# Context and x exchange roles in the first stage of a cross-attention and expert kernel

## The chip, the core and the metric

The kernel runs on one core of a Trainium2 chip. Times are device microseconds (us) of one execution. The core has TensorE (PE; its weight loads are shown as PEld), VectorE (DVE), ScalarE (ACT), GpSimd (POOL) and SyncE (SP), which here only issues DMAs. The engines run side by side; each takes its own instructions in order and waits for the others by semaphores.

## The reference

A block with cross attention and a mixture of experts, eight batches of 512 tokens with 1024 features. Only the beginning of the attention is touched by the change:

```
kv_c   = ctx @ W_kvc                 # [512, 256] a batch
k_rope = rope(kv_c @ W_kr)           # [512, 64], rotary keys
q_c    = layernorm(x) @ W_dq         # [512, 384]
good   = (k_ids <= seg) & (k_ids >= seg - 8)     # mask of the scores
...                                  # queries, keys, values, softmax, W_o
...                                  # router, top 8 of 32 experts, silu(gate) * up, down
```

Everything is float32. The kernel splits each operand of a product into a high part (rounded to the type that TensorE takes at speed) and a low part (the rest), and forms hi*hi + hi*lo + lo*hi: three matmuls where one product is meant.

## The kernel before

Four stages follow each other with a barrier of all engines between them: `compress` (the lines above, for every batch), `attend`, `project_and_route`, `run_experts`. Only `compress` (L104) is changed.

It keeps the weights W_dq, W_kvc and W_kr in SBUF as high and low parts and takes one batch in each trip of `trips` (L161): six in a loop, two written out. For a batch, x and the context lie as [128 tokens, 4, 1024] in the buffers `raw[0]` and `raw[1]`. A product wants the features on the partitions, so TensorE transposes them in 16 groups of four 128x128 blocks, eight for each operand (`transpose`, L301), into four PSUM banks `tp`. ScalarE copies a bank as the high part of `xT` (`evacuate`, L239), VectorE subtracts it from the bank as the low part (`evacuate`, L386; all low parts carry the line of the helper, L67) and frees the bank. The products go into three banks `prod`: three of W_dq (the compressed x, `qc`), two of W_kvc (the compressed context, `kvc`), each of 24 matmuls, and one of W_kr on `kvc` with 6. ScalarE and VectorE split them the same way, with a semaphore `prod_done` per product, which SP waits for to store them. x is normalised before it is transposed: VectorE takes `moments` (L362), ScalarE the root (`deviation`, L235), VectorE `normalise` (L378), and TensorE's first transposition of x waits for `xn_ok`. The rotary product is turned by four copies of ScalarE and three operations of VectorE. Beside all this ScalarE and VectorE make the mask of a batch, which GpSimd's queue stores.

The order is written out by hand for each engine, and the trips are interleaved: TensorE does product 0 of x, four groups of context transposes, product 1, four groups, product 2, then the two products of the context with the groups of the next batch's x between and behind them, then the rotary product. SP issues all loads and stores of the stage but the mask's in one order, so a wait in its queue holds all that stand behind it. ScalarE's queue brings the segment ids and the keys. GpSimd's queue, once the ids are there, blanks two rows of outputs and fills the routing table of a later stage.

A part of the weights' raw copies borrows buffers that are written later: W_dq those of `qc`, W_kvc that of the context (`wkvc_raw`, L134), W_kr one of the rotary buffers. `w_lo` counts the weights that are split; SP loads the first context when it has reached 3 (L186).

Of the kernel before, what the change touches and what calls it, by code (L numbers as in the profile page):

```python
# [103 lines left out]
def compress(nc, x, ctx_in, itok, W_dq, W_kvc, W_kr, ident_in, cos_in, sin_in, keys_in, pads_in, qcT, kvcT, krT, masks,  # L104
# [4 lines left out]
    CTX_FIRST, X_FIRST = 4, 5  # L109
    with ExitStack() as ctx:  # L110
# [3 lines left out]
        raw = [mem.sb("x_raw", [P, LT, D]), mem.sb("ctx_raw", [P, LT, D])]  # L114
# [3 lines left out]
        xT = [[mem.sb(f"{n}T_{s}", [P, DC, L], F32R) for s in ("hi", "lo")] for n in ("x", "ctx")]  # L118
# [15 lines left out]
        wkvc_raw = raw[1][:, 0:KVC * DC // D, :].rearrange("p t d -> p (t d)").rearrange("p (c n) -> p c n", n=KVC)  # L134
        wkr_raw = swapped[:, 0:KVCC * 2 * R].rearrange("p (c n) -> p c n", c=KVCC)

        pieces = [([a[:, h * half_w:(h + 1) * half_w, :] for a in wdq], wdq_raw[h]) for h in range(2)]
        pieces += [([a[:] for a in wkvc], wkvc_raw), ([a[:] for a in wkr], wkr_raw)]

        ident_in_ok, consts_in, w_in = mem.sem("ident_in"), mem.sem("consts_in"), [mem.sem(f"{n}_in") for n in ("wdq0", "wdq1", "wkvc", "wkr")]  # L140
# [28 lines left out]
        def _(sp):  # L169
            def load_x(start):  # L170
                for t in range(LT):
                    sp.dma_start(raw[0][:, t:t + 1, :], tokens(x, start + t * P, 1)).then_inc(x_in[t], 16)

            for h in range(2):
                sp.dma_start(wdq_raw[h], W_dq.rearrange("(h c p) n -> h p c n", p=P, h=2)[h]).then_inc(w_in[h], 16)
            sp.dma_start(ident[:], ident_in).then_inc(ident_in_ok, 16)
            load_x(0)
            sp.dma_start(wkvc_raw, W_kvc.rearrange("(c p) n -> p c n", p=P)).then_inc(w_in[2], 16)
# [7 lines left out]
            sp.wait_ge(w_lo, 3)  # L186
            sp.dma_start(raw[1][:], tokens(ctx_in, 0)).then_inc(ctx_loaded, 16)
            sp.wait_ge(tp_ok, DC)
            load_x(L)

            def trip(b, ahead):
                nxt = sp.snap(b * L + L) if ahead == 2 else b * L + L
                if ahead:
                    sp.wait_ge(tp_ok, b * NT + NT)
                    sp.sem_inc(carry, 1)
                    sp.dma_start(raw[1][:], tokens(ctx_in, nxt)).then_inc(ctx_loaded, 16)

                for done, dram, parts, sem in ((QCC, qcT, qc, qc_stored), (QCC + KVCC, kvcT, kvc, stored), (NM, krT, kr, stored)):
                    if done == NM and ahead == 2:
                        later = sp.snap(b * L + 2 * L)  # L200
                        sp.wait_ge(tp_ok, b * NT + NT + DC)
                        sp.sem_inc(carry, 1)
                        load_x(later)
                    if done == NM:
                        sp.wait_ge(qc_stored, b * 32 + 32)
                        sp.sem_inc(qc_free, 1)
                    sp.wait_ge(prod_done, b * NM + done + PB)
                    for s in range(2):
                        sp.dma_start(dram[s][b], parts[s][:].bitcast(F32)).then_inc(sem, 16)
                sp.wait_ge(stored, b * 64 + 64)  # L210
                sp.sem_inc(out_free, 1)

# [19 lines left out]
        def _(act):  # L232
# [23 lines left out]
            split(0)  # L256
            split(1)
            deviation(0)
            split(2)
            split(3)  # L260
            for n in range(DC):
                evacuate(0, n)
            act.wait_ge(ids_ok, 2)

            def trip(b, ahead):
                def product(m, dst):
                    act.wait_ge(prod_ok, b * NM + m + 1)
                    if m in (0, QCC):
                        act.wait_ge(qc_free if m == 0 else out_free, b + 1)
                    act.activation(dst, prod[m % PB][:], ACT.Copy).then_inc(prod_hi, 1)  # L270

                product(0, qc[0][:, 0, :])
# [6 lines left out]
                if ahead:  # L279
                    deviation(b + 1)  # L280
# [1475 lines left out]
```

## Time and profile before

| | |
|---|---|
| median of 3 runs | 6745.62 us (6744.23 to 6748.0) |
| the profiled execution | 6744.73 us, of it span 6742.9 us |
| PE busy | 6562.7 us, 97% of the span |
| DVE, ACT, POOL busy | 52%, 38%, 31% |
| granted clock of TensorE | 0.99 on the mean |
| first stage | to 355.85 us, when the next stage's first load is issued |

A timeline row gives the start in us from the span's start, the duration, the engine, the line, the operation, what it writes and reads, how many were merged (x...), and in brackets how long the engine was idle before and what ended that. An engine with a q (SPq, ACTq) is its queue that issues DMAs; what it shows is the issue, not the transfer.

### The profile page before, as it was taken

Reading aid. Unit: us, or ns where it says so; the run is one execution under the profiler, and the core shown is the slowest. Engines: PE = TensorE matmul, PEld = TensorE weight load, DVE = VectorE, ACT = ScalarE, POOL = GpSimd, SP = SyncE. Lnnn points to the kernel's source line nnn. Section 1 sums busy time; section 2 is a strip of 40 time slices with the busy share of each in tenths; the row PEclk is TensorE's granted clock in tenths of the full one; section 3 lists DMA queues with packets and bytes.
Section 4 is the critical chain, followed back from the end, with each engine's and each line's share of the span. In section 5 each row is a group of like instructions: output and inputs, shape, how many; then the busy total and the mean of one; then the engine's idle time right before and its main releaser. Section 6 shows DMA issues by size and latency. Waiting matters only on the chain.

```text
span 6742.9 us, 117013 instructions
## 1 busy us (share of the span) xinstructions
PE 6562.7 (97%) x33628; PEld 5808.4 (86%) x33629; DVE 3518.8 (52%) x6639; ACT 2590.3 (38%) x4522; POOL 2085.7 (31%) x1999
## 2 busy tenths in 40 slices
PE   7989999999999899997999999999999999999999
PEld 6768888888888688886999999999999999999998
DVE  5657777777777643343444444444444444444443
ACT  3456666666666522222223232322223223332322
POOL 0010000100100023333445454444545545554553
PEclk9999999999999999998999999999999999999999
DMA  6442222122212233332545454555546545554553
GB/s 211 183 159 96 82 96 74 69 96 82 82 61 84 101 119 102 105 109 97 123 109 137 109 137 110 128 119 125 122 109 153 122 109 137 138 137 109 128 118 71
DMA packets 526342, 768.83 MB, mean 114 GB/s; under 512 B 217024, under 2 KB 352321, under 8 KB 526146
## 3 DMA queue, kind: packets, MB, share of 16 engines
q1 hardware_dynamic: 253218, 473.89, 20.8%
q0 software_dynamic: 110016, 292.17, 19.9%
q10 hardware_dynamic: 163040, 1.95, 1.4%
q8 instruction: 33, 0.54, 0.0%
q14 instruction: 35, 0.29, 0.0%
HBM read 527.10 MB, written 250.09 MB: 115 GB/s over the span
## 4 chain that ended last, share of the span: by engine, by line
PE 52%; DMA 0%; issue 0%; ACTq 0%; POOL 0%; DVE 0%; SPq 0%; ACT 0%; DVEq 0%; POOLq 0%
PE d_gate L61 6%; PE d_up L61 6%; PE d_gate L60 6%; PE d_gate L62 6%; PE d_up L60 6%; PE d_up L62 6%; PE d_yps L62 6%; PE d_yps L61 6%; PE d_yps L60 6%; PE d_hturn L1582 1%; DMA d_raw<-in_L_ffn_down_proj 0%; DMA out_rows<-d_y,d_slots 0%; ACTq L1505 0%; POOL d_x L1454 0%; DMA d_x<-x1n,d_rows 0%
## 5 line engine op out<-in xcount | busy, mean ns | idle before, releaser
L1454 POOL DMA_INDIRECT d_x<-x1n,d_rows x1088 | 1105.6, 1016 | 357.7 <-issue 346.7
L1464 POOL DMA_INDIRECT out_rows<-d_y,d_slots x272 | 478.5, 1759 | 1440.6 <-issue 1045.1
L60 PE MATMUL d_gate<-d_w_hi,d_xT_hi 128*128 128x384 f32 x2176 | 759.3, 349 | 44.2 <-DVE d_xT_lo L67 43.2
L61 PE MATMUL d_gate<-d_w_lo,d_xT_hi 128*128 128x384 f32 x2176 | 739.1, 340 | 0.0
L61 PE MATMUL d_up<-d_w_lo,d_xT_hi 128*128 128x384 f32 x2176 | 737.1, 339 | 0.0
L62 PE MATMUL d_gate<-d_w_hi,d_xT_lo 128*128 128x384 f32 x2176 | 736.5, 338 | 0.0
L60 PE MATMUL d_up<-d_w_hi,d_xT_hi 128*128 128x384 f32 x2176 | 735.2, 338 | 0.0
L62 PE MATMUL d_up<-d_w_hi,d_xT_lo 128*128 128x384 f32 x2176 | 734.9, 338 | 0.0
L1513 ACT ACTIVATE d_xT_hi<-d_turned 128x512 fp32r<-128x512 f32 x544 | 313.9, 624 | 944.8 <-PE d_up L62 835.4
L60 PE MATMUL d_yps<-d_w_hi,d_hT_hi 128*128 128x512 f32 x1632 | 644.3, 395 | 2.1 <-DVE d_hT_lo L67 2.1
L62 PE MATMUL d_yps<-d_w_hi,d_hT_lo 128*128 128x512 f32 x1632 | 645.1, 395 | 0.0
L61 PE MATMUL d_yps<-d_w_lo,d_hT_hi 128*128 128x512 f32 x1632 | 644.4, 395 | 0.0
L1679 DVE TENSOR_TENSOR d_inner<-d_silu,d_up 128x384 f32<-128x384 f32 x272 | 150.5, 553 | 904.6 <-PE d_up L62 798.0
L778 ACT ACTIVATE b_probs<-b_probs,b_nmax 128x512 f32<-128x512 f32 x512 | 371.0, 725 | 369.1 <-DVE b_nmax L847 367.2
L1538 ACT ACTIVATE d_silu<-d_gate 128x384 f32<-128x384 f32 x272 | 133.7, 492 | 962.7 <-PE d_gate L62 962.7
L1636 DVE STREAM_TRANSPOSE d_turned<-d_x 128x1024 f32<-128x1024 f32 x272 | 338.4, 1244 | 297.4 <-issue 279.8
L1650 DVE TENSOR_SCALAR d_y<-d_yps,d_slots 128x512 f32<-128x512 f32 x272 | 204.1, 750 | 541.5 <-PE d_yps L62 535.1
L60 PEld LDWEIGHTS d_gate<-d_w_hi,d_xT_hi 128*128 128x128 f32 x2176 | 411.2, 189 | 44.9 <-DVE d_xT_lo L67 41.7
L60 PE MATMUL c_acc<-c_wo_hi,c_oT_hi 128*128 128x512 f32 x1024 | 405.7, 396 | 22.4 <-DVE c_wo_lo L67 22.2
L1085 POOL DMA_INDIRECT table<-c_entry,c_slot x256 | 247.7, 967 | 552.7 <-DVE c_slot L1284 477.0
L847 DVE CUSTOM_DVE_ANT_0 b_probs<-b_scores,b_mask 128x512 f32<-128x512 f32 x512 | 350.7, 685 | 127.3 <-PE b_scores L693 124.5
L61 PEld LDWEIGHTS d_gate<-d_w_lo,d_xT_hi 128*128 128x128 f32 x2176 | 411.3, 189 | 0.0
(239 smaller groups left out, 14877.6 us busy)
## 6 DMA issues: line engine op xcount, KB each, us to landing
d_raw<-in_L_ffn_gate_proj SPq DMA_DIRECT2D x64, 768.0 KB, 5.8
d_raw<-in_L_ffn_up_proj SPq DMA_DIRECT2D x64, 768.0 KB, 6.4
d_raw<-in_L_ffn_down_proj SPq DMA_DIRECT2D x64, 768.0 KB
outT<-b_out SPq DMA_DIRECT2D x129, 256.0 KB, 2.0
c_raw<-outT SPq DMA_DIRECT2D x124, 256.0 KB, 5.0
b_qc_hi<-qcT_hi SPq DMA_DIRECT2D x32, 768.0 KB, 4.3
b_qc_lo<-qcT_lo SPq DMA_DIRECT2D x32, 768.0 KB, 5.8
d_tokens<-table ACTq DMA_DIRECT2D x1088, 0.5 KB
```

The source lines that it names most:

```text
L60: pe.matmul(out, lhsT_hi, rhs_hi, start=start, stop=False)
L61: pe.matmul(out, lhsT_hi, rhs_lo, start=False, stop=False)
L62: return pe.matmul(out, lhsT_lo, rhs_hi, start=False, stop=stop)
L778: act.activation(probs[i][:, t, :], probs[i][:, t, :], ACT.Exp, bias=nmax[:, i, t:t + 1], scale=-1.0, accum_out=rsum[:, i, t:t + 1]).then_ ...
L847: dve.tensor_tensor_reduce(probs[i][:, t, :], s_ps[t % SB][:], mask[odd][:, t, :], -SCALE, 3e38, ALU.add, ALU.min, nmax[:, i, t:t + 1]).th ...
L1085: pool.indirect_dma_start(table, bass.IndirectOffsetOnAxis(slot[i % 2][:, k:k + 1].bitcast(U32), 0), entry[i % 2][:, k, :], None).then_inc ...
L1454: pool.indirect_dma_start(xg[i % 2][:, n, :], None, x1n.rearrange("t (a d) -> (t a) d", a=QUARTERS), bass.IndirectOffsetOnAxis(rows[i][:, ...
L1464: pool.indirect_dma_start(out, bass.IndirectOffsetOnAxis(slots[i][:, 0:1].bitcast(U32), 0), y[i % 2][:], None, compute_op=ALU.add).then_in ...
L1513: act.activation(xT[0][:, half, :], turned[:, half, :], ACT.Copy).then_inc(x_hi, 1)
L1636: dve.transpose(turned[:].rearrange("p c (n q) -> p c n q", q=BLOCK), xg[i % 2][:].rearrange("p n (c j) -> p c n j", j=BLOCK)).then_inc(x_ ...
L1650: dve.tensor_scalar(y[i % 2][:, BANK:D], y_ps[1][:], slots[i][:, 1:2].bitcast(F32), None, ALU.mult).then_inc(y1_out, 1)
L1679: dve.tensor_tensor(inner[:], silu[:], u_ps[:, 0:M], ALU.mult).then_inc(inner_ok, 1)
```

## The change

In the first stage the context takes the place that x had, and x that of the context:

- The context is loaded first and transposed first; its two products come first in a trip, then the first product of x, the rotary product on the compressed context, and the other two of x. The rotary keys are so turned inside the trip, the mask is taken behind that, and the compressed x is stored last.
- x of the next batch is normalised at a trip's end, behind the transposes of the next context.
- The raw W_kvc moves from the context's buffer to `away` (the buffer of the mask's distances), and the first context load has no wait ahead of it. The loads of the weights are issued behind those of context and x, W_kvc in between.
- TensorE begins the first product with W_kvc alone split (`w_lo` 1) and waits for all four pieces ahead of the first product of x. The first product of each operand waits for its low parts chunk by chunk (`ready`), where one wait stood ahead of the product.
- SP loads the next context as the first thing of a trip, x behind the store of the compressed context, and waits at a trip's end for the stores of the compressed x.

```diff
-    CTX_FIRST, X_FIRST = 4, 5
+    X_FIRST, CTX_FIRST = 4, 3
+    C0, X0, KR, X1, X2 = 0, 2, 3, 4, 5
...
-        wkvc_raw = raw[1][:, 0:KVC * DC // D, :].rearrange("p t d -> p (t d)").rearrange("p (c n) -> p c n", n=KVC)
+        wkvc_raw = away[:].rearrange("p t q -> p (t q)").rearrange("p (c n) -> p c n", n=KVC)
...
@@ SP, trip @@
+                if ahead:
+                    sp.wait_ge(tp_ok, b * NT + DC)
+                    sp.sem_inc(carry, 1)
+                    sp.dma_start(raw[0][:], tokens(ctx_in, nxt)).then_inc(ctx_loaded, 16)
+                store(X0, kvcT, kvc, stored)
                 if ahead:
                     sp.wait_ge(tp_ok, b * NT + NT)
                     sp.sem_inc(carry, 1)
...
+                    load_x(nxt)
+                store(KR + 1, krT, kr, stored)
                 sp.wait_ge(stored, b * 64 + 64)
                 sp.sem_inc(out_free, 1)
+                store(NM, qcT, qc, qc_stored)
+                sp.wait_ge(qc_stored, b * 32 + 32)
+                sp.sem_inc(qc_free, 1)
...
@@ TensorE, trip @@
-                def product(m, w, rhs, cols, chunks):
+                def product(m, w, rhs, cols, chunks, ready=None):
                     pe.wait_ge(prod_done, b * NM + m + 1)
                     for c in range(chunks):
+                        if ready is not None:
+                            pe.wait_ge(tp_done, b * NT + ready + c + 1 + TPB)
...
-                pe.wait_ge(w_lo, len(pieces))
-                pe.wait_ge(tp_done, b * NT + DC + TPB)
-                compress_x(0)
-                for n in range(CTX_FIRST):
-                    transpose(b, DC + n)
-                compress_x(1)
-                for n in range(CTX_FIRST, DC):
-                    transpose(b, DC + n)
-                compress_x(2)
-                pe.wait_ge(tp_done, b * NT + NT + TPB)
-                compress_ctx(0)
+                pe.wait_ge(w_lo, 1)
+                compress_ctx(0)
+                for n in range(X_FIRST):
+                    transpose(b, DC + n)
+                compress_ctx(1)
+                for n in range(X_FIRST, DC):
+                    transpose(b, DC + n)
+                pe.wait_ge(w_lo, len(pieces))
+                compress_x(0, X0)
                 if ahead:
-                    for n in range(X_FIRST):
+                    for n in range(CTX_FIRST):
                         transpose(b + 1, n)
-                compress_ctx(1)
+                pe.wait_ge(prod_done, b * NM + X0 + PB)
+                product(KR, wkr, kvc, slice(0, P), KVCC)
+                compress_x(1, X1)
                 if ahead:
-                    for n in range(X_FIRST, DC):
+                    for n in range(CTX_FIRST, DC):
                         transpose(b + 1, n)
-                pe.wait_ge(prod_done, b * NM + QCC + KVCC + PB)
-                product(NM - 1, wkr, kvc, slice(0, P), KVCC)
+                compress_x(2, X2)
...
@@ VectorE, ahead of the trips @@
             split(0)
+            for n in range(DC):
+                evacuate(0, n)
+            moments(0)
             split(1)
-            moments(0)
-            normalise(0)
             split(2)
             split(3)
-            for n in range(DC):
-                evacuate(0, n)
+            normalise(0)
```

Three places in the order of the instructions show it. First SP's queue at the stage's start; `a_qc_hi` and `a_qc_lo` are the borrowed buffers that take the raw W_dq, `a_swapped` takes W_kr. Before:

```order
L175 DMA a_qc_hi<-in_L_xattn_W_dq 128x4x384
L175 DMA a_qc_lo<-in_L_xattn_W_dq 128x4x384
L176 DMA a_ident<-in_ident 128x128
L172 DMA a_x_raw<-in_x 128x1024 x4
L178 DMA a_ctx_raw<-in_L_xattn_W_kvc 128x8x256
L180 DMA a_swapped<-in_L_xattn_W_kr 128x2x64 x2
L182 DMA a_cos<-in_cos 128x512
L183 DMA a_sin<-in_sin 128x512
L187 DMA a_ctx_raw<-in_ctx 128x4x1024 [waits a_w_lo]
```

And after the change:

```order
L176 DMA a_ident<-in_ident 128x128
L177 DMA a_ctx_raw<-in_ctx 128x4x1024
L178 DMA a_away<-in_L_xattn_W_kvc 128x8x256
L174 DMA a_x_raw<-in_x 128x1024 x4
L181 DMA a_qc_hi<-in_L_xattn_W_dq 128x4x384
L181 DMA a_qc_lo<-in_L_xattn_W_dq 128x4x384
L183 DMA a_swapped<-in_L_xattn_W_kr 128x2x64 x2
L185 DMA a_cos<-in_cos 128x512
L186 DMA a_sin<-in_sin 128x512
```

The context's load lost its wait and went to the front, with W_kvc behind it; W_dq went from the front to behind x.

Second, SP's queue at the end of a trip of the loop, where the branch leads back to the trip's first wait. Before:

```order
L207 REGISTER_ALU [waits a_qc_stored]
L209 ISA [waits a_prod_done]
L209 DMA krT_hi<-a_kr_hi 128x512
L209 DMA krT_lo<-a_kr_lo 128x512
L210 ISA
L163 REGISTER_ALU [waits a_stored]
L163 COMPARE_AND_BRANCH
```

And after the change:

```order
L196 DMA krT_lo<-a_kr_lo 128x512
L208 ISA
L194 REGISTER_ALU [waits a_stored]
L196 ISA [waits a_prod_done]
L196 DMA qcT_hi<-a_qc_hi 128x1536
L196 DMA qcT_lo<-a_qc_lo 128x1536
L211 ISA
L165 REGISTER_ALU [waits a_qc_stored]
L165 COMPARE_AND_BRANCH
```

The stores of the compressed x and the wait for their landing now end the trip, ahead of the next trip's context load.

Third, TensorE at the head of the trip, where the first product begins (`a_prod0` is the first of the three product banks). Before:

```order
L329 ISA [waits a_w_lo]
L316 ISA [waits a_tp_done]
L60 MATMUL a_prod0<-a_xT_hi,a_wdq_hi 128x512 [waits a_prod_done]
L61 MATMUL a_prod0<-a_xT_lo,a_wdq_hi 128x512
L62 MATMUL a_prod0<-a_xT_hi,a_wdq_lo 128x512
L60 MATMUL a_prod0<-a_xT_hi,a_wdq_hi 128x512
```

And after the change:

```order
L316 ISA [waits a_w_lo]
L319 ISA [waits a_prod_done]
L60 MATMUL a_prod0<-a_ctxT_hi,a_wkvc_hi 128x512 [waits a_tp_done]
L61 MATMUL a_prod0<-a_ctxT_lo,a_wkvc_hi 128x512
L62 MATMUL a_prod0<-a_ctxT_hi,a_wkvc_lo 128x512
L319 REGISTER_ALU
L60 MATMUL a_prod0<-a_ctxT_hi,a_wkvc_hi 128x512 [waits a_tp_done]
```

The product is one of the context, and each chunk of three matmuls begins with a register step and a wait for `tp_done` of its own.

## Rows read from the trace of the kernel before

**Rows 1.** View of TensorE's waits, stretches 28:83, 83:312, 312:356 (total, times, longest).

```profile
PE a_tp L308 <- DVE a_x_raw L382: 30.4, 2, 29.2
...
PE a_tp L308 <- DVE a_x_raw L382: 7.5, 6, 1.3
PE a_prod L60 <- DVE a_kvc_lo L67: 0.9, 5, 0.2
...
PE a_prod L60 <- DVE a_kvc_lo L67: 1.4, 1, 1.4
```

**Rows 2.** Timeline of the start, all engines.

```profile
1.48 12.44 ACTq L234 DMA_DIRECT2D a_keys<-in_keys  x1
...
13.95 1.28 ACT L254 ACT_TABLE_LOAD   x1 [13.79 <-issue]
...
16.76 1.76 DVE L67 TENSOR_TENSOR a_wdq_lo<-a_qc_hi,a_wdq_hi 128x1536 fp32r<-128x1536 f32 x1 [16.62 <-ACT a_wdq_hi L254]
...
20.11 4.84 DVE L367 BATCH_NORM_STATS2 a_stats<-a_x_raw 128x6 f32<-128x512 f32 x8
...
22.84 0.84 POOL L223 DMA_DIRECT2D table<-in_pad_entries  x1
...
25.76 1.89 ACT L254 ACTIVATE a_wkvc_hi<-a_ctx_raw 128x2048 fp32r<-128x2048 f32 x1
...
28.99 2.29 DVE L67 TENSOR_TENSOR a_wkvc_lo<-a_ctx_raw,a_wkvc_hi 128x2048 fp32r<-128x2048 f32 x1
...
29.18 5.54 PE L308 MATMUL a_tp<-a_ident,a_x_raw 128*128 128x128 f32 x32 [29.18 <-DVE a_x_raw L382]
...
47.70 3.67 PE L308 MATMUL a_tp<-a_ident,a_ctx_raw 128*128 128x128 f32 x16 [5.43 <-DMA a_ctx_raw<-in_ctx]
```

**Rows 3.** DMA queues, stretches 8:14 and 31.5:40 (packets, MB, share of 16 engines).

```profile
q1 hardware_dynamic: 740, 2.21, 97.3%
q10 hardware_dynamic: 740, 0.00, 7.6%
...
q0 software_dynamic: 140, 0.56, 101.2%
q1 hardware_dynamic: 18, 0.07, 2.1%
```

**Rows 4.** Timeline of TensorE: second trip's start, last trip's start, last matmul.

```profile
82.92 0.49 PE L60 MATMUL a_prod<-a_xT_hi,a_wdq_hi 128*128 128x512 f32 x1
...
312.83 0.47 PE L60 MATMUL a_prod<-a_xT_hi,a_wdq_hi 128*128 128x512 f32 x1 [0.18 <-issue]
...
346.53 0.39 PE L62 MATMUL a_prod<-a_kvc_hi,a_wkr_lo 128*128 128x512 f32 x1
```

**Rows 5.** Timelines of ScalarE, VectorE and SP, last trip and stage's end.

```profile
333.01 0.60 ACT L270 ACTIVATE a_qc_hi<-a_prod 128x512 fp32r<-128x512 f32 x1 [4.64 <-PE a_prod L62]
...
333.64 0.69 DVE L67 TENSOR_TENSOR a_qc_lo<-a_prod,a_qc_hi 128x512 fp32r<-128x512 f32 x1 [2.99 <-ACT a_qc_hi L270]
...
334.74 0.43 SPq L209 DMA_DIRECT2D qcT_lo<-a_qc_lo  x1
...
352.08 0.69 DVE L67 TENSOR_TENSOR a_kr_lo<-a_turned,a_kr_hi 128x512 fp32r<-128x512 f32 x1 [0.69 <-ACT a_kr_hi L293]
...
355.85 0.40 SPq L560 DMA_DIRECT2D b_qr_raw<-in_L_xattn_W_qr  x1
```

**Rows 6.** Landing times: store at 334.74; all loads of the context's buffer.

```profile
qcT_lo<-a_qc_lo SPq DMA_DIRECT2D x1, 768.0 KB, 4.8
...
DMA to landing us min/median/max: 8.3/8.8/16.3
```

**Rows 7.** View by line, mask (times, shapes, count, busy us, mean ns).

```profile
L406 DVE TENSOR_SCALAR a_mask<-a_away 128x2048 bf16<-128x2048 f32 x8 | 9.7, 1218 | 0.0
```

**Rows 8.** Timeline of TensorE, from the third product of a trip to the fourth.

```profile
294.38 0.39 PE L62 MATMUL a_prod<-a_xT_hi,a_wdq_lo 128*128 128x512 f32 x1
...
294.61 0.39 PE L60 MATMUL a_prod<-a_ctxT_hi,a_wkvc_hi 128*128 128x512 f32 x1
```

More of the change, by code:

```diff
@@ L117, in compress @@
         wkr = [mem.sb(f"wkr_{s}", [P, KVCC, 2 * R], F32R) for s in ("hi", "lo")]
-        xT = [[mem.sb(f"{n}T_{s}", [P, DC, L], F32R) for s in ("hi", "lo")] for n in ("x", "ctx")]
+        xT = [[mem.sb(f"{n}T_{s}", [P, DC, L], F32R) for s in ("hi", "lo")] for n in ("ctx", "x")]
         qc = [mem.sb(f"qc_{s}", [P, QCC, L], F32R) for s in ("hi", "lo")]
@@ L171, in load_x @@
                 for t in range(LT):
-                    sp.dma_start(raw[0][:, t:t + 1, :], tokens(x, start + t * P, 1)).then_inc(x_in[t], 16)
+                    sp.dma_start(raw[1][:, t:t + 1, :], tokens(x, start + t * P, 1)).then_inc(x_in[t], 16)
+            sp.dma_start(ident[:], ident_in).then_inc(ident_in_ok, 16)
+            sp.dma_start(raw[0][:], tokens(ctx_in, 0)).then_inc(ctx_loaded, 16)
+            sp.dma_start(wkvc_raw, W_kvc.rearrange("(c p) n -> p c n", p=P)).then_inc(w_in[0], 16)
+            load_x(0)
             for h in range(2):
[L175 to L178, printed above, removed]
+                sp.dma_start(wdq_raw[h], W_dq.rearrange("(h c p) n -> h p c n", p=P, h=2)[h]).then_inc(w_in[1 + h], 16)
             for half in range(2):
@@ L185, in _, with store @@
                 sp.sem_inc(free, 1)
[L186 to L189, printed above, removed]
             def trip(b, ahead):
                 nxt = sp.snap(b * L + L) if ahead == 2 else b * L + L
+                def store(done, dram, parts, sem):
+                    sp.wait_ge(prod_done, b * NM + done + PB)
+                    for s in range(2):
+                        sp.dma_start(dram[s][b], parts[s][:].bitcast(F32)).then_inc(sem, 16)
+                if ahead:
[3 more added lines that the diff above has]
+                store(X0, kvcT, kvc, stored)
                 if ahead:
@@ L195, in trip @@
                     sp.sem_inc(carry, 1)
[L196 to L209, printed above, removed]
+                    load_x(nxt)
+                store(KR + 1, krT, kr, stored)
                 sp.wait_ge(stored, b * 64 + 64)
                 sp.sem_inc(out_free, 1)
+                store(NM, qcT, qc, qc_stored)
+                sp.wait_ge(qc_stored, b * 32 + 32)
+                sp.sem_inc(qc_free, 1)
             trips(sp, trip)
@@ L302, in transpose @@
                 if n == 0:
+                    pe.wait_ge(ctx_loaded, b * 16 + 16)
+                if n == DC:
                     pe.wait_ge(xn_ok, b * LT + LT)
[L304 to L305 removed]
                 pe.wait_ge(tp_done, b * NT + n + 1)
@@ L390, in _ @@
             split(0)
+            for n in range(DC):
+                evacuate(0, n)
+            moments(0)
             split(1)
-            moments(0)
-            normalise(0)
             split(2)
             split(3)
-            for n in range(DC):
-                evacuate(0, n)
+            normalise(0)
             dve.wait_ge(consts_in, 32)
@@ L442, in trip @@
                 dve.tensor_tensor(turned[:], turned[:], swapped[:], ALU.add).then_inc(turned_ok, 1)
-                dve.wait_ge(prod_hi, b * NM + NM)
+                penalties()
+                dve.wait_ge(prod_hi, b * NM + KR + 1)
                 low_part(dve, kr[1][:], turned[:], kr[0][:]).then_inc(prod_done, 1)
+                compressed(1, X1)
+                if ahead:
+                    for n in range(CTX_FIRST, DC):
+                        evacuate(b + 1, n)
+                    moments(b + 1)
+                    normalise(b + 1)
+                compressed(2, X2)
             trips(dve, trip)
```

85 lines of the change are left out of this document (37 added, 48 removed).

## The prediction

> **What bounds the kernel now.** I read the page first. Its table of engines and its clock row say that TensorE is the engine to look at: it is busy in all but three hundredths of the span, and the granted clock is nine tenths or more in every slice but one. Three of the four stages are not touched, so only TensorE's idle time in the first stage can be won, and that is what the view of waits was asked for, in three stretches [rows 1]. The reader is to see three things. In the first batch TensorE stands 29.2 us until x is normalised, and 1.2 us more for the second batch's x. In the six trips after it, 7.5 us go to the same wait (1.25 a trip) and 0.9 us to the low parts of the compressed context (0.15 a trip). In the last trip 1.4 us go to those low parts, with nothing left to do meanwhile.
>
> Then the timeline of the start, for what makes the first wait long [rows 2], the DMA view by queue [rows 3], the places where trips begin [rows 4], and the end of the stage with the landing times [rows 5, 6]. The second idle stretch of the start is in rows 2 as well: TensorE begins the context's transposes at 47.70, after 5.43 us of waiting for the context, whose load was only issued once the weights had left its buffer.
>
> **The start.** The context needs no normalisation, so its transposes now come first and the weights W_kvc get a buffer of their own. I follow the longest chain. ScalarE is held by its own DMA issue until 13.92 (1.48 + 12.44), as before. That issue waits for room in its queue, whose small packets go one for one with the load queue's (740 beside 740 [rows 3]); the load queue now brings larger packets first, so I add 1.5 us (bounds 0 and 4): 15.4. Then 1.3 for the table, 1.89 for the high parts of W_kvc, 0.1 to hand over: 18.7. VectorE's low parts, 2.29: 21.0. The first low part of a context chunk, 0.69 [rows 5]: 21.7. Four transpose groups wait for the freed banks; sixteen transposes after an idle stretch took 3.67, so they end at 25.4, and the last chunk's high and low parts (0.60 and 0.69, with 0.2 between) at 26.9. From the start of the moments to the first transpose of x before took 29.18 - 20.11 = 9.07; into that now fall the low parts of W_dq (20.11 - 16.76 = 3.35) and of W_kr (an eighth of the size of W_kvc: 0.3). So the transposes of x begin at 26.9 + 9.07 + 3.65 = 39.6.
>
> The product of the context that stands between costs nothing: it runs while VectorE does moments. The chunk waits matter only here. Its first chunks are ready, its last at 26.9, and it ends some 8 us before x is ready. So without chunk waits the first trip would come out the same.
>
> At 39.6 there remain eight transpose groups, four products, the rotary product and the eight groups of the next batch. Exactly that many remained at 47.70 before, where the transposes also began after an idle stretch. That remainder took 82.92 - 47.70 = 35.2 [rows 2, 4], with 1.2 of waiting for x and 0.2 for the low parts in it [rows 1]. Taking off these and adding 0.1 (below): 33.9. The second trip begins at 73.5 and not at 82.92: **9.4 us won**. Bounds: 7 with ScalarE held 4 us longer, 12 with no delay there and transposes at full clock.
>
> For this the loads must have landed. The load queue moved 2.21 MB in 6 us [rows 3], 0.37 MB a us. Up to W_kr it has 7.0 MB to bring, 19 us, so they are in by 22 to 25; the splits want W_dq at 27 and W_kr at 30. The cosines come later still, but VectorE asks for them only after normalising, at 39.
>
> **A trip.** Of 38.3 us ((312.83 - 82.92) / 6 [rows 4]) the idle part is 1.4. The wait for x: ahead of the moments VectorE loses the mask, 1.22 [rows 7], and gets one low part more, 0.69; TensorE has one transpose group more ahead of it (0.5, half the cold 0.92) and the loop's head, which shows 0.18 of issue [rows 4]. That is 1.2 of the 1.25, so the wait all but goes. What is late next is VectorE: the rotary chain from the rotary product to its low part takes 5.9 (346.92 to 352.77 [rows 4, 5]), and the product now behind it only 24 x 0.227 = 5.4. So that product's low part and the first of five transposed chunks come some 0.5 us later, and the fifth group waits for its bank: I charge 0.1 to 0.2 above what the fifth group cost before. The wait for the compressed context's low parts goes whole: a product and seven groups now stand between. Per trip 1.25 + 0.15 - 0.1 = 1.3, over six trips **7.8 us**. Bounds: 0.1 a trip if 0.6 of the wait stays and the rotary chain costs its whole 0.5, 1.4 if all idle time goes: 0.6 to 8.4.
>
> The chunk waits in the two first products of a trip are met long before they are reached. Seven more waits by two products by eight trips make 112. Between two products of the trip before stand register steps and two waits already met, and the first matmul starts 0.23 after the last one, as any other does [rows 8]: price 0, which I take. The other end is a wait that is met late, 0.2 [rows 1], 22 us in all.
>
> **The end.** The last product is now x's, whose operands are there: the 1.4 us go. After it came, in the rotary chain and its stores, 346.92 to 355.85 = 8.9 until the next stage's first load. Now: 0.05 + 0.60 ScalarE, 0.69 VectorE, then the store, whose second half is issued 0.41 after the low part ended (334.74 - 334.33) and lands 4.8 after that [rows 5, 6], and 0.3 for the barrier: 6.85. **2.1 us won**, 3.5 with the 1.4. Bounds 2.5 and 4.
>
> **Sum.** 9.4 + 7.8 + 1.4 + 2.1 = 20.7. The profiled execution took 6744.73; 6744.73 - 20.7 = 6724.0. The median of the runs, 6745.62, lies 0.9 above it: 6725. The bounds together: 10 to 24 us won.
>
> **Rivals.**
> - The table fill catches the weights. GpSimd's fill of the routing table is issued at 22.84, and while it runs the load queue got 18 packets to its 140 [rows 3]; the context's load under it took 16.3 us [rows 6]. The fill is still under way at 40 [rows 3]; I estimate its end at 42. If W_dq's second half or W_kr is queued when it begins, normalising waits for that end: the transposes of x begin at 42 + 0.7 for the split + 3.3 for normalising = 46.0, the start wins 3.0 and not 9.4, the time is 6731. For it: 2.1 MB more stand ahead of the weights. Against: the fill waits for the id load of ScalarE's queue, which the same loads delay.
> The Trainium skill, DMA: Bandwidth & Descriptors, section "Queues, rings and completion order", says that an engine takes turns between the queues it has work for, a whole packet at a time. The 740 beside 740 agree with it; the 18 beside 140 do not. By the rule this rival would cost a few us and be hidden, by the row it costs 6.4; I keep the row's price.
> - The reload of the context comes too late: **slower**. One queue, SP's, now waits for the stores of the low parts of the last product before it issues the next context load. That low part lies behind normalising, which by the above ends shortly before the next trip's first product (5.4), so 0.7 later is about 5.8 us into that trip; with 5.3 for the store (0.41 + 4.8 and 0.1) the load is issued at 11.1, and TensorE wants it after three products and eight groups, at 19.9. It covers 8.8 us. The loads took 8.3 to 8.8 with the mask's store beside them, which now lies elsewhere, so nothing is lost; at 9.4 it is 0.6 a trip. It turns the sign from 8.8 + 20.7 / 6 = 12.3 us on. At the 16.3 of the load under the table fill, 7.5 a trip, 45 in all: 6770.
> - The chunk waits cost 0.1 each, midway: 11 us, 6736, no change that shows. For it: a register step and a wait every 0.68 us. Against: rows 8.
> - The change does not shorten the stage, because the next stage waits for something else: its first load waits for all engines, and GpSimd's last mask store now ends before the last product. Only the 2.1 would be lost, 6727; it stays in the forecast.
>
> **How the numbers follow.** Forecast 0.74; weights caught 0.11; chunk waits or another loss of some 10 us 0.09; reload late 0.06. A measurement of this kernel tells 0.2%, 13.5 us, from no change: faster is below 6732.1. Of the forecast's 0.74 all but 0.01 is faster, of the weights caught 0.06, since that case lies on the border: faster 0.79, same 0.01 + 0.05 + 0.09 = 0.15, slower 0.06. The range runs from 6718, beyond the sum's bounds by a little, to 6737, which takes in weights caught and chunk waits.
>
> **What would show it.** Right: transposes of the context before 15 us, those of x near 40, the second trip's first product near 73, trips of 37.0, no wait for x over 0.3, no wait for the context's load, and 6.9 us from the last product to the next stage's first load. Wrong: a wait of VectorE for W_kr's or W_dq's high parts past 30 us (weights caught); a wait for the context in every trip (reload); gaps between chunks of a first product above those of the second (chunk waits).

## The result and the profile after

The changed kernel took 6718.84 us (median of 6 runs, 6718.03 to 6723.23) beside 6744.08 for the kernel before on the same chip: ratio 0.9963, 95% interval 0.9951 to 0.9975. That is 25 us won. The prediction said 6725 with a range from 6718 to 6737, so the time lies inside, near its lower end. The profiled execution took 6718.84 at a span of 6716.5.

Where the time came from is read at the four places at which the prediction put its terms. First TensorE's timeline of the changed kernel (start, duration, operation): the second trip's first product, the last trip's, and the last matmul of the stage.

```profile
68.34 0.39 PE L60 MATMUL a_prod<-a_ctxT_hi,a_wkvc_hi 128*128 128x512 f32 x1
...
290.96 0.39 PE L60 MATMUL a_prod<-a_ctxT_hi,a_wkvc_hi 128*128 128x512 f32 x1
...
322.86 0.39 PE L62 MATMUL a_prod<-a_xT_hi,a_wdq_lo 128*128 128x512 f32 x1
```

Then SP's queue at the stage's end: the last store's second half and the next stage's first load.

```profile
325.01 0.43 SPq L196 DMA_DIRECT2D qcT_lo<-a_qc_lo  x1
330.12 0.39 SPq L559 DMA_DIRECT2D b_qr_raw<-in_L_xattn_W_qr  x1
```

Against [rows 4, 5] these give the sum. The last matmul ends at 322.86 + 0.39 = 323.25; before, at 346.53 + 0.39 = 346.92.

| term | before, us | after, us | won | predicted |
|---|---|---|---|---|
| start, to the second trip | 82.92 | 68.34 | 14.58 | 9.4 |
| six trips (each) | 38.32 | 37.10 | 7.29 | 7.8 |
| last trip | 34.09 | 32.29 | 1.80 | 1.4 |
| tail, to the next stage's first load | 8.93 | 6.87 | 2.06 | 2.1 |
| sum (355.85 - 330.12) | | | 25.73 | 20.7 |

Three terms came out within about half a microsecond; the start was sized 5 us too small. What lies behind the next stage's first load is not touched by the change; it takes 6387.0 us of the span before and 6386.4 after. In the profiles of all the kernels below it lies between 6383.9 and 6390.8, so a difference of a few microseconds between two times is safer read at that load than in the time. TensorE's waits after (total, times, longest), in the first 84 us and then in the trips, answer to [rows 1]:

```profile
PE a_tp L308 <- DMA a_ctx_raw<-in_ctx: 10.1, 1, 10.1
PE a_tp L308 <- DVE a_x_raw L383: 8.0, 1, 8.0
PE a_tp L308 <- DVE a_ctxT_lo L67: 5.1, 2, 4.8
...
PE a_tp L308 <- DMA a_ctx_raw<-in_ctx: 4.3, 6, 0.8
PE a_tp L308 <- DVE a_ctxT_lo L67: 1.6, 6, 0.3
```

The reader is to see that the wait for x is gone from the trips, and that a new one stands there, 0.72 us a trip for the next context's load. The forecast had none. The timeline of the start, all engines:

```profile
1.44 9.22 ACTq L235 DMA_DIRECT2D a_keys<-in_keys  x1
...
10.10 3.65 PE L308 MATMUL a_tp<-a_ident,a_ctx_raw 128*128 128x128 f32 x16 [10.10 <-DMA a_ctx_raw<-in_ctx]
...
13.65 1.91 ACT L255 ACTIVATE a_wkvc_hi<-a_away 128x2048 fp32r<-128x2048 f32 x1 [1.67 <-DMA a_away<-in_L_xattn_W_kvc]
...
15.59 2.29 DVE L67 TENSOR_TENSOR a_wkvc_lo<-a_away,a_wkvc_hi 128x2048 fp32r<-128x2048 f32 x1 [15.45 <-ACT a_wkvc_hi L255]
...
23.49 4.83 DVE L368 BATCH_NORM_STATS2 a_stats<-a_x_raw 128x6 f32<-128x512 f32 x8
...
28.90 1.75 DVE L67 TENSOR_TENSOR a_wdq_lo<-a_qc_hi,a_wdq_hi 128x1536 fp32r<-128x1536 f32 x1
...
35.82 3.67 PE L308 MATMUL a_tp<-a_ident,a_x_raw 128*128 128x128 f32 x16 [7.98 <-DVE a_x_raw L383]
```

ScalarE leaves its DMA issue at 10.66 (1.44 + 9.22), not at the predicted 15.4, and then waits 1.67 us for W_kvc to land. From there the chain runs much as worked out: from moments to x's transposes 12.33 us (35.82 - 23.49; 9.07 + 3.65 = 12.72 predicted), from these to the second trip 32.5 (33.9 predicted).

### The profile page after: what moved, and what is told of

Same layout as the page of the kernel before. It is cut to its first block, busy times and chain, and to the rows that moved or that the text cites. A ratio compares the mean times of both kernels' runs of the same rounds, so it can differ in the third digit from the quotient of the medians.

```text
span 6716.5 us, 117056 instructions
## 1 busy us (share of the span) xinstructions
PE 6559.0 (98%) x33628; PEld 5808.5 (86%) x33629; DVE 3517.6 (52%) x6639; ACT 2590.3 (39%) x4522; POOL 2087.4 (31%) x1999
## 3 DMA queue, kind: packets, MB, share of 16 engines
q1 hardware_dynamic: 253218, 473.89, 20.7%
## 4 chain that ended last, share of the span: by engine, by line
PE 52%; DMA 0%; issue 0%; ACTq 0%; POOL 0%; DVE 0%; SPq 0%; ACT 0%; DVEq 0%; POOLq 0%
PE d_gate L61 6%; PE d_up L61 6%; PE d_gate L60 6%; PE d_gate L62 6%; PE d_up L62 6%; PE d_up L60 6%; PE d_yps L62 6%; PE d_yps L61 6%; PE d_yps L60 6%; PE d_hturn L1581 1%; DMA d_raw<-in_L_ffn_down_proj 0%; DMA out_rows<-d_y,d_slots 0%; ACTq L1504 0%; POOL d_x L1453 0%; DMA d_x<-x1n,d_rows 0%
## 5 line engine op out<-in xcount | busy, mean ns | idle before, releaser
L60 PE MATMUL d_gate<-d_w_hi,d_xT_hi 128*128 128x384 f32 x2176 | 758.8, 349 | 44.2 <-DVE d_xT_lo L67 43.2
L846 DVE CUSTOM_DVE_ANT_0 b_probs<-b_scores,b_mask 128x512 f32<-128x512 f32 x512 | 350.7, 685 | 127.5 <-PE b_scores L692 124.7
```

What stands on the lines that cost most here:

```text
L60: pe.matmul(out, lhsT_hi, rhs_hi, start=start, stop=False)
L846: dve.tensor_tensor_reduce(probs[i][:, t, :], s_ps[t % SB][:], mask[odd][:, t, :], -SCALE, 3e38, ALU.add, ALU.min, nmax[:, i, t:t + 1]).th ...
```

## Experiments

Each edit is made on the changed kernel unless it says otherwise.

**The chunk waits.** The rival to "price 0 and no part in it" is that the exchange lives on them.

```diff
-                        if ready is not None:
-                            pe.wait_ge(tp_done, b * NT + ready + c + 1 + TPB)
+                        if ready is not None and c == 0:
+                            pe.wait_ge(tp_done, b * NT + ready + DC + TPB)
```

> The changed kernel, but the first product of the context and the first product of x each wait once, for the low parts of all eight chunks. Theory A (the chunk waits carry part of the gain): the first product of x directly follows the transposes of its own last five chunks (119.91 after 118.24 in the second trip), whose low parts end near 122.8; it would begin there, 2.5 to 3 us later, in each of eight trips, so 18 to 24 us of the 25 won are lost, about 6740 us. The context's first product loses nothing inside the trips, as its low parts are long done, and in the first trip the later start hides under the wait for x. Theory B (as the prediction priced them, at 0 either way): no wait above 0.3 us appears at either first product, and the time stays at 6718 to 6720.

Measured: 6741.92 us (6738.47 to 6744.70), ratio to the kernel before 0.9996 (0.9986 to 1.0005). Of the 25 us 2.6 are left beside the kernel before, and the interval takes in none. At the next stage's first load, 350.72, it is 5.1 us ahead of the kernel before and 20.6 behind the changed one: the start keeps most of its gain (second trip at 71.39) and the trips lose more than theirs. In this kernel's trips the view of TensorE's waits has a new line:

```profile
PE a_prod L60 <- DVE a_xT_lo L67: 12.4, 6, 2.1
```

TensorE's timeline behind one of these waits, and then the table by stretch (start and end, length, busy time and count of PE, PEld, DVE, ACT and POOL, granted clock, DMA share, GB/s), show what it can drag along; the table's third line is the stretch behind another of the six waits:

```profile
88.06 0.50 PE L60 MATMUL a_prod<-a_xT_hi,a_wdq_hi 128*128 128x512 f32 x1 [2.06 <-DVE a_xT_lo L67]
...
89.44 0.63 PE L61 MATMUL a_prod<-a_xT_lo,a_wdq_hi 128*128 128x512 f32 x1
89.87 0.63 PE L62 MATMUL a_prod<-a_xT_hi,a_wdq_lo 128*128 128x512 f32 x1
```

```profile
88.06:92.50 4.44, 4.44 (x12) 3.53 (x13) 0.00 (x0) 0.00 (x0) 0.00 (x0) 0.62 0.95 321
92.50:97.00 4.50, 4.50 (x27) 3.89 (x26) 0.94 (x2) 1.57 (x4) 0.00 (x0) 1.00 1.03 421
...
168.31:172.70 4.39, 4.32 (x19) 3.54 (x20) 0.02 (x1) 0.00 (x0) 0.00 (x0) 1.00 0.98 331
```

After 1.9 us of transposes and 2.06 us without work the granted clock is 0.62 over the next 4.4 us, most of them at the lower level of 1.2 GHz. Twelve matmuls take 4.44 us where at 2.4 GHz they take 12 x 0.227 = 2.7, so the wait cost another 1.7 us here. It does not always: in two of the six trips the clock behind the same wait stays at 1.00, as in the third line. Those two trips take 38.6 us, the other four 40.1 to 40.2. The mean is (309.17 - 71.39) / 6 = 39.63, 2.53 more than 37.10; with 2.07 of waiting and the 0.72 for the context now hidden, 2.53 + 0.72 - 2.07 = 1.2 a trip on the mean is the clock. The Trainium skill, TensorE: Matmul & The Clock Gate, section "Part 1: The HAM clock gate", gives 426.7 ns from start to start for 512 columns in the cold state; the 0.43 between the two rows above agrees.

The same place in the changed kernel, VectorE and TensorE:

```profile
119.68 2.48 DVE L67 TENSOR_TENSOR a_xT_lo<-a_tp,a_xT_hi 128x512 fp32r<-128x512 f32 x4
...
119.91 0.47 PE L60 MATMUL a_prod<-a_xT_hi,a_wdq_hi 128*128 128x512 f32 x1
```

The product begins while VectorE has only started on the last four chunks' low parts (four, and not five as expected above). It reaches the last chunk 7 x 0.68 us later, at 124.7, some 2.5 us after that chunk's low part is there (119.68 + 2.48). The context's first product behaves as predicted: its one wait holds the first trip's product for 1.4 us, and x's transposes still begin at 35.87 (35.82 with chunk waits).

**The late context.** The next load is issued ahead of the stores of x's compressed form, the first one ahead of the trips.

```diff
+            sp.wait_ge(tp_ok, DC)
+            sp.dma_start(raw[0][:], tokens(ctx_in, L)).then_inc(ctx_loaded, 16)
 ...
-                if ahead:
-                    sp.wait_ge(tp_ok, b * NT + DC)
 ...
+                if ahead == 2:
+                    later = sp.snap(b * L + 2 * L)
+                    sp.wait_ge(tp_ok, b * NT + NT + DC)
 ...
                 store(NM, qcT, qc, qc_stored)
```

> The changed kernel, but the load of the next batch's context is issued ahead of the stores of x's compressed form, so that it no longer waits for the low parts of the last product; the first one is issued ahead of the trips. Theory A (the wait of 0.72 us a trip for the context is the late issue, the small form of the reload rival): the six waits go, the trip falls from 37.10 to 36.4 us, 4.3 us in all, about 6714.5 us. Theory B (the wait is only passed on, since TensorE's next limit, the low parts behind normalising, stands right behind it): trips stay within 0.2 of 37.1 and a new wait of about 0.5 us a trip shows elsewhere, 6718 us.

Measured: 6713.41 us (6711.11 to 6714.05). The wait for the context is gone from the trips. TensorE's timeline has the second and the last trip's first product:

```profile
68.19 0.39 PE L60 MATMUL a_prod<-a_ctxT_hi,a_wkvc_hi 128*128 128x512 f32 x1
...
285.21 0.39 PE L60 MATMUL a_prod<-a_ctxT_hi,a_wkvc_hi 128*128 128x512 f32 x1
```

A trip takes (285.21 - 68.19) / 6 = 36.17, 0.93 less than 37.10. Theory A holds, and the wait had cost 0.2 more than the 0.72 that the view of waits shows. In the changed kernel the load stood where these rows of VectorE, SP and TensorE show it:

```profile
110.75 0.69 DVE L67 TENSOR_TENSOR a_qc_lo<-a_prod,a_qc_hi 128x512 fp32r<-128x512 f32 x1
...
112.03 0.38 SPq L196 DMA_DIRECT2D qcT_lo<-a_qc_lo  x1
...
117.44 0.41 SPq L201 DMA_DIRECT2D a_ctx_raw<-in_ctx  x1
...
126.37 0.32 PE L308 MATMUL a_tp<-a_ident,a_ctx_raw 128*128 128x128 f32 x1 [0.74 <-DMA a_ctx_raw<-in_ctx]
```

**The freed buffer alone**, on the kernel before: raw W_kvc in another buffer, the context's first load with the initial loads.

```diff
-        wkvc_raw = raw[1][:, 0:KVC * DC // D, :].rearrange("p t d -> p (t d)").rearrange("p (c n) -> p c n", n=KVC)
+        wkvc_raw = away[:].rearrange("p t q -> p (t q)").rearrange("p (c n) -> p c n", n=KVC)
 ...
+            sp.dma_start(raw[1][:], tokens(ctx_in, 0)).then_inc(ctx_loaded, 16)
 ...
-            sp.wait_ge(w_lo, 3)
-            sp.dma_start(raw[1][:], tokens(ctx_in, 0)).then_inc(ctx_loaded, 16)
```

> The kernel before, with one part of the change alone: the raw W_kvc lies in another buffer, so that the context's first load is issued with the initial loads and does not wait for the weights. Theory A (the start is won by two things, the freed load and the exchange): the wait of 5.4 us for the context goes, its transposes begin near 42.3 instead of 47.70, the second trip near 77 instead of 82.9, 5 to 6 us won over the kernel before, about 6738.5 us; the other 9 of the 14.6 won at the start then come from the exchange. Theory B (the extra 2.1 MB in the first queue hold up x, or the table fill holds the context): the wait for x grows from 29.2 by some 3 us or more, and the gain is under 2 us.

Measured: 6737.15 us (6736.09 to 6742.40), ratio 0.9990 (0.9981 to 1.0000): the time alone hardly tells it from the kernel before. Its TensorE timeline does:

```profile
42.34 1.91 PE L307 MATMUL a_tp<-a_ident,a_ctx_raw 128*128 128x128 f32 x16
...
75.11 0.49 PE L60 MATMUL a_prod<-a_xT_hi,a_wdq_hi 128*128 128x512 f32 x1
```

The second trip begins 7.8 us earlier than in [rows 4], somewhat more than expected: the wait of 5.4 goes, and the transposes behind it run at full clock (1.91 for sixteen, 3.67 in [rows 2]). So of the 14.6 won at the start the freed buffer alone gives some 8; by subtraction 7 are left for the exchange.

**Loads under the table fill.** W_dq's second half and W_kr are issued only when the variance is there; the cosines and sines go ahead of them.

```diff
 ...
+            sp.dma_start(cos[:], cos_in).then_inc(consts_in, 16)
+            sp.dma_start(sin[:], sin_in).then_inc(consts_in, 16)
+            sp.wait_ge(var_ok, 1)
+            sp.dma_start(wdq_raw[1], W_dq.rearrange("(h c p) n -> h p c n", p=P, h=2)[1]).then_inc(w_in[2], 16)
 ...
```

> The changed kernel, but the second half of W_dq and W_kr are issued only once VectorE has the variance of x (29 us), so that they must come in while GpSimd's table fill (24.8 to 47.2) runs. They are 1.02 MB, about 220 packets. Theory A (two queues take turns, packet by packet, as 151 beside 151 packets from 28 to 31 us): the load runs at about half speed, W_dq lands 7 to 8 us after its issue, near 37, VectorE's low parts and normalising are some 8 to 9 us later, the transposes of x begin near 43 to 45 and the second trip near 77. Theory B (the fill starves the load queue, as 18 packets beside 140 in the kernel before): it lands at the end of the fill, 45 to 47, the transposes of x begin near 52, the second trip near 85.

Measured: 6736.69 us in one run, 18 above the changed kernel. The half issued at 29.17 lands 2 us behind the fill (issued at 24.67, landed at 44.2) and keeps ScalarE waiting until then, as ScalarE's timeline shows:

```profile
46.38 1.48 ACT L256 ACTIVATE a_wdq_hi<-a_qc_lo 128x1536 fp32r<-128x1536 f32 x1 [22.00 <-DMA a_qc_lo<-in_L_xattn_W_dq]
```

In the DMA view by queue, from 31 to 38 us, the fill's queue is the only one listed:

```profile
q0 software_dynamic: 113, 0.46, 88.9%
```

Theory B holds, and the second trip begins at 86.22. The one-for-one stretch that theory A leaned on was read wrongly: what ran beside the load queue there were GpSimd's two stores of zeros (issued at 23.50 and 24.25), not the fill behind them. Its rows, from 29 to 30 us of the changed kernel:

```profile
q0 software_dynamic: 53, 0.22, 52.7%
q1 hardware_dynamic: 50, 0.20, 49.7%
```

The Trainium skill, DMA: Bandwidth & Descriptors, section "Queues, rings and completion order", has the engine take turns between queues, a whole packet at a time. Beside the zero stores the trace agrees (53 to 50); beside the fill it does not (113 to 0), unless what the profile counts there are parts of one packet, which no run here shows.

**W_kvc ahead of the context.**

```diff
+            sp.dma_start(wkvc_raw, W_kvc.rearrange("(c p) n -> p c n", p=P)).then_inc(w_in[0], 16)
             sp.dma_start(raw[0][:], tokens(ctx_in, 0)).then_inc(ctx_loaded, 16)
-            sp.dma_start(wkvc_raw, W_kvc.rearrange("(c p) n -> p c n", p=P)).then_inc(w_in[0], 16)
```

> The changed kernel, but W_kvc is loaded ahead of the context. Theory A (the start now hangs on the landing of W_kvc, for which ScalarE stands 1.67 us until 13.65): its high parts begin at about 12, when ScalarE has its table, VectorE's low parts 1.6 us earlier than 15.59, and everything behind them too: x's transposes at 34.2 and not 35.82, the second trip at 66.7, about 6717 us. The context comes some 3 us later (13 and not 10.10), which its evacuations, behind the weights anyway, hide. Theory B (the order of the loads sets how fast ScalarE's id packets go, so ScalarE is released later than 10.66 by as much): nothing won or 1 to 3 us lost at the start, 6719 to 6722.

Measured: 6716.85 us (6713.93 to 6719.29).

```profile
12.44 1.91 ACT L255 ACTIVATE a_wkvc_hi<-a_away 128x2048 fp32r<-128x2048 f32 x1
...
34.10 3.67 PE L308 MATMUL a_tp<-a_ident,a_x_raw 128*128 128x128 f32 x16 [8.44 <-DVE a_x_raw L383]
...
67.59 0.39 PE L60 MATMUL a_prod<-a_ctxT_hi,a_wkvc_hi 128*128 128x512 f32 x1
```

W_kvc's landing was the limit: x's transposes begin 1.7 us earlier. Only 0.75 of it reaches the second trip in this execution, since the stretch from these transposes to the second trip varies: 32.5 in the changed kernel, 33.3 in its repeat below, 33.5 here. The clock is what differs. From 40 to 44 us, just behind the transposes, it is 1.00 in the first profile of the changed kernel and 0.81 in the repeat, 0.76 us of full clock, with the same order of instructions; in this run it is 0.78 from 38 to 42 us. The time alone, 2 us with overlapping spreads, would decide nothing.

**The rotary product left at the end of the batch**, one part of the change undone.

```diff
-    C0, X0, KR, X1, X2 = 0, 2, 3, 4, 5
+    C0, X0, X1, X2, KR = 0, 2, 3, 4, 5
 ...
-                store(KR + 1, krT, kr, stored)
+                store(X2 + 1, qcT, qc, qc_stored)
+                store(NM, krT, kr, stored)
+                sp.wait_ge(qc_stored, b * 32 + 32)
+                sp.sem_inc(qc_free, 1)
                 sp.wait_ge(stored, b * 64 + 64)
                 sp.sem_inc(out_free, 1)
-                store(NM, qcT, qc, qc_stored)
 ...
-                product(KR, wkr, kvc, slice(0, P), KVCC)
                 compress_x(1, X1)
 ...
                 compress_x(2, X2)
+                product(KR, wkr, kvc, slice(0, P), KVCC)
 ...
```

> The changed kernel, but the rotary product stays where it was, at the end of the batch: one part of the change undone. Theory A (as the prediction has it, the product's place is worth the rotary chain in the tail): from the last matmul of the stage to the next stage's first load 8.9 us and not 6.87, 2.06 lost; inside the trips the wait of 0.27 us a trip for a transposed chunk's low part, which I put down to the rotary chain on VectorE, goes, 1.6 won; in sum about 6719 us. Theory B (those 0.27 us are VectorE's evacuations themselves, not the rotary chain): they stay, and the time is about 6721 us. Either way the load of the context, now behind the rotary store, keeps its wait of 0.5 to 0.9 us a trip.

Measured: 6727.93 us (6725.16 to 6729.56), 9 above the changed kernel (8 by the kernel before that was timed beside each): neither theory. At the next stage's first load 6.9 us are lost, 336.99 for 330.12. The tail is as said, 336.99 - 328.04 = 8.95. The 0.27 a trip for a transposed chunk of the context stays at 1.6 in six trips, so they are not the rotary chain's. The rest was not foreseen. ScalarE's and TensorE's waits in the trips:

```profile
ACT a_kvc_hi L271 <- SPq L212: 26.3, 6, 5.3
...
PE a_tp L308 <- DVE a_xT_lo L67: 3.8, 6, 1.5
```

ScalarE stands 4.4 us a trip for SP's release of the buffers of the compressed context, which follows the landing of the rotary store; x's evacuations queue behind it, and TensorE waits for a bank. Trips are 37.38 although the wait for the context is hidden, and the last is 34.5. The start is 0.9 later, which is no more than it varies by itself (below). So the product's early place also brings the rotary store in ahead of the next batch's first product.

**x ahead of the low parts of W_dq and W_kr.**

```diff
             moments(0)
+            normalise(0)
             split(1)
             split(2)
             split(3)
-            normalise(0)
```

> The changed kernel, but at the start VectorE normalises x before it takes the low parts of W_dq and W_kr, which the first product of x wants only after two products of the context. Theory A (as the prediction's chain has it, these low parts stand on the path to x): x's transposes begin 3.8 us earlier (32.0 and not 35.82), the second trip at 64.5 and not 68.34, about 6715 us. Theory B (they were hidden, because the square root on ScalarE or the evacuations behind them limit as well): under 1 us won, 6718 us.

Measured: 6715.92 us (6713.20 to 6719.97).

```profile
32.35 3.68 PE L308 MATMUL a_tp<-a_ident,a_x_raw 128*128 128x128 f32 x16 [3.98 <-DVE a_x_raw L383]
...
65.56 0.39 PE L60 MATMUL a_prod<-a_ctxT_hi,a_wkvc_hi 128*128 128x512 f32 x1
```

x's transposes come 3.5 us earlier and the second trip 2.8: these low parts did stand on the path, as the prediction's 3.65 had it.

**This and the early context load together.**

> The changed kernel with two edits: x is normalised ahead of the low parts of W_dq and W_kr at the start, and the next context is loaded ahead of the stores of x's compressed form, as in the run in which that took the wait for the context away (6713.4 us). If the two gains add up, 3.8 us less than that run: about 6709.6 us. If the earlier second trip meets a later wait (its context load lies behind the table fill, its x behind the first stores), less than half of that: 6712 us.

Measured: 6712.13 us (6710.33 to 6712.46), 1.3 below the early load alone, 2.2 if each is taken against the kernel before that was timed beside it. The second trip begins at 65.42 and the next stage's first load is issued at 321.64, 2.7 earlier than with the early load alone (324.34). So inside the stage the gains add up, 2.7 of the 2.8 that this edit gave at the second trip; it is less than the 3.8 expected because the edit alone gave less. The rest of the time's difference is no more than what lies behind that load varies by.

**What let ScalarE go at 10.66.** In the changed kernel's DMA view by queue the ids (q10) run alone from 2.5 to 3 us, and one for one from 4 to 4.5 us (packets, MB, share of 16 engines):

```profile
q10 hardware_dynamic: 781, 0.00, 86.5%
...
q1 hardware_dynamic: 45, 0.18, 93.8%
q10 hardware_dynamic: 53, 0.00, 5.9%
```

The load queue is empty in the first of these: the 64 KB identity is through, and the context, issued at 1.38, brings its first packets at about 3.5. To test it, the context goes first:

```diff
-            sp.dma_start(ident[:], ident_in).then_inc(ident_in_ok, 16)
             sp.dma_start(raw[0][:], tokens(ctx_in, 0)).then_inc(ctx_loaded, 16)
+            sp.dma_start(ident[:], ident_in).then_inc(ident_in_ok, 16)
```

> The changed kernel, but the context's first load is issued ahead of the identity, which was the small first load of that queue. Theory A (ScalarE is released early, at 10.66, because its id packets run alone between the end of the 64 KB identity and the context's first packets: 1400 of them from 2.5 to 3.5 us; afterwards they go one for one): without that stretch the 2350 or so id packets that had gone when ScalarE was released in the kernel before pair with 512 packets of the context, 512 of W_kvc, 512 of x and some 800 of W_dq, 6.5 MB at 0.37 MB a us: ScalarE is released at 17 to 20, W_kvc's high parts begin at 18 to 21 and not 13.65, the second trip some 5 to 7 us later than 68.34, about 6725 us. Theory B (the ids run faster because the context's packets are larger or because the later loads are issued later): ScalarE is released at 10 to 12, and the time stays within 2 us of 6718.8.

Measured: 6725.12 us (6721.05 to 6726.88), 6.6 above the unaltered kernel beside it.

```profile
1.48 16.84 ACTq L235 DMA_DIRECT2D a_keys<-in_keys  x1
...
19.65 1.91 ACT L255 ACTIVATE a_wkvc_hi<-a_away 128x2048 fp32r<-128x2048 f32 x1
...
75.42 0.39 PE L60 MATMUL a_prod<-a_ctxT_hi,a_wkvc_hi 128*128 128x512 f32 x1
```

From 2.5 to 3.5 us the DMA view of this run lists no id packet at all. ScalarE is released at 18.32, and the second trip begins 7.1 us later (5.8 later than in the repeat below). Theory A holds: the order of two loads, one of 64 KB, is worth 6 to 7 us.

**Three edits together, and the changed kernel again.**

> The changed kernel with three edits, each tried before: W_kvc loaded ahead of the context, x normalised ahead of the low parts of W_dq and W_kr, and the next context loaded ahead of the stores of x's compressed form. If the start gains add up (0.75 and 2.8 us of the second trip's first product in the runs apart) and the trips stay at 36.2 to 36.3: second trip near 64.7, about 6711 us, 7 to 8 us below the changed kernel. If one start limit hides the other, 6712 us.

> The changed kernel itself, unaltered, timed beside the two others on the same chip, so that they can be compared with it: 6718 to 6719 us by either theory, ScalarE released near 10.7 and trips of 37.1 us; a release that differs by over 1 us would say that the head start of the ids is chance.

Measured: with all three 6708.97 us (6706.78 to 6712.81), unaltered 6718.54 (6717.96 to 6720.24). The first faces the kernel before at 0.9951 (0.9937 to 0.9965). Its second and last trips begin here:

```profile
63.11 0.39 PE L60 MATMUL a_prod<-a_ctxT_hi,a_wkvc_hi 128*128 128x512 f32 x1
...
280.25 0.39 PE L60 MATMUL a_prod<-a_ctxT_hi,a_wkvc_hi 128*128 128x512 f32 x1
```

A trip is 36.19 us, and the start wins more than the sum of its parts in the runs apart (68.34 - 63.11 = 5.2 against 3.5): with W_kvc earlier, TensorE did all transposes of the context in one run, 6.19 us from 13.02. This version beats both kernels. In the repeat ScalarE is released at 10.42 and the second trip begins at 69.64, 1.3 later than in the first profile: W_kvc lands 0.56 later (its high parts begin at 14.21), and the clock costs the 0.76 told above. That much of a start is chance.

## Why the prediction was right, and where it was not

- **Start: a term mis-sized, 9.4 for 14.6.** The step that failed is "I add 1.5 us (bounds 0 and 4): 15.4" for ScalarE's release. It was 10.66, below the lower bound of that step as well. I reasoned that larger packets ahead hold the ids up longer, which holds once both queues run; it overlooked that a queue whose first load is small leaves the engines to the other. With the context first the release was 18.32, the direction I had argued. The limit then became W_kvc's landing, which stood in no step and took 1.67 of the 4.7 back. So the high parts of W_kvc begin 3.1 us earlier than worked out; up to x's transposes another 0.7 comes in, and behind them 1.4 (32.5 for 33.9), half of it TensorE's clock, which rose later in the repeat (0.76, as told above). The repeat's second trip, 69.64, makes the start's gain 13.3: still outside the 7 to 12 that were given for it.
- **The chunk waits: price right, role wrong.** At "price 0" they cost nothing. The prediction's own sign, gaps between the chunks of a first product, is absent in TensorE's timeline of the changed kernel; the step from the first chunk to the second takes the same 0.23 as all others:

```profile
106.04 0.39 PE L62 MATMUL a_prod<-a_ctxT_hi,a_wkvc_lo 128*128 128x512 f32 x1
106.27 0.39 PE L60 MATMUL a_prod<-a_ctxT_hi,a_wkvc_hi 128*128 128x512 f32 x1
```

  But "met long before they are reached" and "The chunk waits matter only here" missed what they are for. With them x's first product may stand directly behind its own transposes; with one wait instead nearly all of the gain is lost. I compared them with no waits at all, and not with the wait that they replace.
- **Trips: 37.10 for 37.0, two errors that nearly cancel.** The wait for x went, as said. "No wait for the context's load" failed by 0.72 a trip: the load was issued at 117.44, 11.9 into a trip that began at 105.58, where I had 11.1. The low part ended 5.9 in (5.8 predicted) and the store landed 11.1 in, but SP, which had 0.1 in my sum, issued the load only 0.7 later. The load then took 8.9 us, as sized. This is the second rival at a small size. The fifth transposed chunk waited 0.27, which the run with the rotary product last shows not to be the rotary chain that I blamed. Against these stand 0.7 to 0.8 a trip that were in no term. Matmuls start 0.23 apart while a row lasts 0.39 ([rows 8]), so a wait costs some 0.2 more than the idle time that I took for it, and two such waits went. The loop's head took 0.55 from start to start in the kernel before, where 0.23 is usual, and costs nothing now. TensorE's timeline before:

```profile
159.06 0.39 PE L62 MATMUL a_prod<-a_kvc_hi,a_wkr_lo 128*128 128x512 f32 x1
159.61 0.49 PE L60 MATMUL a_prod<-a_xT_hi,a_wdq_hi 128*128 128x512 f32 x1 [0.16 <-DVE a_xT_lo L67]
```

- **Last trip and tail: right.** 1.8 for 1.4 and 2.06 for 2.1; the rotary product put back gives 8.95 again.
- **Rivals.** The weights were not caught. ScalarE was free early, but the keys behind the ids landed at 22.84, and at 20.9 before, so the fill was issued at 24.82 for 22.84, and W_dq was in at 24.35: the delay that the prediction named against this rival came, and it was close. The rival's mechanism is real: weights issued under the fill cost 18 us, as the row of 18 beside 140 had it. The chunk waits at 0.1 each did not show. That only the 2.1 be lost did not come.

## What to carry over

When an operand and its consumer become neighbours in an engine's queue, ask what wait stands between them: one wait for the whole operand cost here nearly all that the new order won, a wait a chunk nothing. Compare a new wait with the one it replaces, not with none. A gap of two microseconds on TensorE cost here more than its length in four trips of six, and the order of two first loads moved a start by 6 to 7 us; both are read from rows.

## What the runs showed of the hardware

- After 2.06 us without work, with 1.9 us of transposes ahead of them, TensorE's next matmuls went at a granted clock of 0.62 to 0.66 over 4.4 us in four trips of six, and at 1.00 in the two others; after the 0.74 us for the context it stayed at 1.00.
- Loads issued at 29 us, while the table fill was under way, got no packet from 31 to 38 us; beside the stores of zeros the load queue got every second one (50 beside 53).
- The first packets of the context came some 2.1 us after its issue at 1.38, and in that gap the other queue sent 1400 packets in a microsecond (2.5 to 3.5 us); from 5 to 6 us, beside the loads, it sent 94.
